# A mixture of experts on one core: the second layer's high and low weights side by side

**Profiler page.** The page is one execution under the profiler, slowest core; times in us unless marked ns, Lnnn a source line. Parts: engine busy times, 40 slices in busy tenths (PEclk is TensorE's granted clock), DMA queues, the critical chain, the costliest instruction groups (busy, mean ns, idle before and its releaser), DMA issues. The chain is left out here.

```text
span 1058.3 us, 26288 instructions
## 1 busy us (share of the span) xinstructions
PE 820.9 (78%) x7323; PEld 584.0 (55%) x7323; DVE 745.2 (70%) x2386; ACT 585.0 (55%) x1327; POOL 692.9 (65%) x944
## 2 busy tenths in 40 slices
PE   2898458888888888579978840479999999999761
PEld 1465337676667777435555530256666666666541
DVE  4599748888888888356777850467877776767872
ACT  2588624444444444265665420257777777777872
POOL 5788056777777777201677675637777777778795
PEclk9999759999999999679999975689999999999996
DMA  6971000000000000010232232325454555541672
GB/s 131 263 197 28 2 1 2 1 0 0 0 0 0 0 0 1 18 29 21 104 112 101 83 134 85 116 61 99 111 108 116 113 112 117 113 108 43 198 212 74
DMA packets 129403, 79.68 MB, mean 75 GB/s; under 512 B 87387, under 2 KB 122807, under 8 KB 129303
## 3 DMA queue, kind: packets, MB, share of 16 engines
q1 hardware_dynamic: 116186, 49.74, 19.2%
q0 software_dynamic: 12256, 28.66, 9.7%
q10 hardware_dynamic: 860, 0.08, 0.1%
HBM read 26.92 MB, written 32.83 MB: 56 GB/s over the span
## 5 line engine op out<-in xcount | busy, mean ns | idle before, releaser
L2072 PE MATMUL bank<-W,hT 128*128 (+1 forms) x1278 | 133.8, 250 | 32.6 <-ACT hT L2124 13.5
L2072 PEld LDWEIGHTS bank<-W,hT 128*128 128x128 f16 x1278 | 99.2, 98 | 79.8 <-issue 40.5
L2320 DVE BATCH_NORM_STATS2 est<-h 128x6 f32<-128x384 f32 x142 | 79.3, 558 | 81.7 <-ACT h L2116 81.0
L974 POOL TENSOR_TENSOR rn<-ms,neghalf 128x24 f32<-128x24 f32 x32 | 133.3, 4167 | 3.3 <-POOL ms L971 1.2
L1988 POOL DMA_INDIRECT y_tok<-y,dest_i x110 | 120.4, 1095 | 21.6 <-issue 21.6
L2059 PE MATMUL bank<-W,exT 128*128 (+1 forms) x590 | 119.9, 335 | 7.1 <-issue 4.0
L1376 POOL DMA_INDIRECT x_rows<-xp,slot_i x96 | 95.5, 995 | 34.7 <-issue 27.6
L2116 ACT ACTIVATE h<-bank 128x384 f32<-128x384 f32 x142 | 69.3, 488 | 50.6 <-PE bank L2059 49.5
L2124 ACT ACTIVATE hT<-bank 128x384 f16<-128x384 f16 x142 | 69.3, 488 | 41.1 <-PE bank L2092 33.7
L1495 PE MATMUL bank<-xnT,w 96*128 96x512 f16 x384 | 88.2, 389 | 2.0 <-ACT xnT L1468 2.0
L1984 POOL TENSOR_TENSOR ers<-eva,neghalf 128x1 f32<-128x1 f32 x142 | 81.3, 572 | 12.1 <-POOL eva L1976 0.5
(11 more groups left out here) (326 smaller groups left out, 1985.5 us busy)
## 6 DMA issues: line engine op xcount, KB each, us to landing
x1buf<-y_tok SPq DMA_DIRECT2D x32, 288.0 KB, 3.6
x_rows<-xp SPq DMA_DIRECT2D x8, 512.0 KB, 3.0
W<-in_L_ffn_fc_w SPq DMA_DIRECT2D x14, 288.0 KB, 6.6
out<-hbuf SPq DMA_DIRECT2D x32, 96.0 KB, 2.2
W<-in_L_ffn_fc_w SPq DMA_DIRECT2D x14, 192.0 KB, 4.6
W<-in_L_ffn_fc_w SPq DMA_DIRECT2D x28, 96.0 KB, 4.9
exT<-x_rows SPq DMA_TRANSPOSE x118
y_tok<-y,dest_i POOLq DMA_INDIRECT x110
```

The lines of the kernel that those rows point to most:

```text
L974: pool.tensor_tensor(rn[:], ms[:], v.neghalf[:, 0:NQ], ALU.pow).then_inc(s.a_rn, 1)
L2072: mm = pe.matmul(YP[m][:, 0:D], hT[:, m, a, c * P:(c + 1) * P], w[:, b, c, :], start=(j == 0 and c == 0), stop=(j == 2 and c == FK - 1))
L2320: dve.bn_stats(st[:, m, :], h[:, m, :]).then_inc(s.e_st, 1)
```

**Timings so far.**

| | before |
|---|---|
| median of 3 runs (lowest to highest) | 1057.88 us (1057.08 to 1059.85) |
| the profiled execution, its own time | 1060.04 us |
| its span | 1058.3 us |
| PE busy over the span | 820.9 us, 78% |
| VectorE (DVE) busy | 745.2 us, 70% |
| GpSimd (POOL) busy | 692.9 us, 65% |
| ScalarE (ACT) busy | 585.0 us, 55% |
| from 800 to 850 us, in the routed tiles: PE, DVE, ACT, POOL busy | 47.68, 35.01, 38.71, 38.96 us |
| PE's share of the chain that ended last | 24% of the span |

**Computes.**

```python
h = jnp.einsum('td,edh->eth', xf, fc1_w) + fc1_b[:, None, :]       # 192 -> 384
h = jax.nn.gelu(h, approximate=False)
mu = h.mean(-1, keepdims=True)
var = h.var(-1, keepdims=True)
h = (h - mu) * jax.lax.rsqrt(var + LN_EPS) * ln_w[:, None, :] + ln_b[:, None, :]
y = jnp.einsum('eth,ehd->etd', h, fc2_w) + fc2_b[:, None, :]       # 384 -> 192
out = jnp.einsum('te,etd->td', combine, y)
```

**Change tried.** The second layer of a tile is now, for each of three chunks of the 384 inputs, one product of the high half with high and low weights side by side (384 columns out), and one of the low half with the high weights, added to the first 192 columns. The bank thus holds two partial sums. ScalarE still scales the first out into `y`; VectorE then adds the second, scaled, to `y`, behind its statistics of that step. For shared tiles VectorE adds first one sum and then the other to `hbuf`. GpSimd's scatter and the reuse of the bank wait for VectorE (`e_yb`) where they waited for ScalarE (`e_ys`).

```diff
             else:
-                eng.wait_ge(s.e_ys, done(n - SHARED_FIRST))
+                eng.wait_ge(s.e_yb, done(n - SHARED_FIRST))
...
-                        pool.wait_ge(s.e_ys, kept)
+                        pool.wait_ge(s.e_yb, kept)
...
                     for c in range(FK):
-                        for j, (a, b) in enumerate(((0, 0), (1, 0), (0, 1))):
-                            mm = pe.matmul(YP[m][:, 0:D], hT[:, m, a, c * P:(c + 1) * P], w[:, b, c, :],
-                                           start=(j == 0 and c == 0), stop=(j == 2 and c == FK - 1))
+                        pe.matmul(YP[m][:, 0:2 * D], hT[:, m, 0, c * P:(c + 1) * P], w[:, :, c, :],
+                                  start=(c == 0), stop=(c == FK - 1), skip_group_check=True)
+                        mm = pe.matmul(YP[m][:, 0:D], hT[:, m, 1, c * P:(c + 1) * P], w[:, 0, c, :],
+                                       start=False, stop=(c == FK - 1), skip_group_check=True)
                     mm.then_inc(s.e_y, 1)
...
                     dve.scalar_tensor_tensor(v.hbuf[:, t, :], YP[k % 2][:, 0:D], rs[:, k:k + 1], v.hbuf[:, t, :],
+                                             ALU.mult, ALU.add).then_inc(s.e_half, 1)
+                    dve.wait_ge(s.e_half, done(t))
+                    dve.scalar_tensor_tensor(v.hbuf[:, t, :], YP[k % 2][:, D:2 * D], rs[:, k:k + 1], v.hbuf[:, t, :],
                                              ALU.mult, ALU.add).then_inc(s.e_ysh, 1)
...
                     dve.bn_aggr(mv[:, k % 4, :], st[:, m, :]).then_inc(s.e_mv, 1)
+                if tile(3) and not is_shared(tile(3)[0]):
+                    n, k, turn = tile(3)
+                    dve.wait_ge(s.e_ys, done(n - SHARED_FIRST))
+                    dve.scalar_tensor_tensor(y[:, k % 4, :], YP[k % 2][:, D:2 * D], rs[:, k % 4:k % 4 + 1], y[:, k % 4, :],
+                                             ALU.mult, ALU.add).then_inc(s.e_yb, 1)
                 if tile(3) and tile(3)[1] % 4 == 0 and not is_shared(tile(3)[0]):
                     destinations(*tile(3))
```

More of the change, by code:

```diff
@@ L1803, in experts @@
                  "e_ahead", "e_mT", "e_meta", "e_h", "e_gelu", "e_hi", "e_lo", "e_st",
-                 "e_mv", "e_va", "e_rs", "e_hT", "e_hTa", "e_hTv", "e_y", "e_ys", "e_ysh", "e_hot", "e_destf", "e_dest",
+                 "e_mv", "e_va", "e_rs", "e_hT", "e_hTa", "e_hTv", "e_y", "e_ys", "e_yb", "e_half", "e_ysh", "e_hot", "e_destf", "e_dest",
                  "e_out0", "e_out1", "e_out2", "e_out3",
@@ L1811, in experts @@
         c_in = (s.c_in0, s.c_in1, s.c_in2, s.c_in3, s.c_in4, s.c_in5, s.c_in6, s.c_in7)
-        own = dict(dve=(s.e_meta, s.e_lo, s.e_st, s.e_mv, s.e_hTv, s.e_ysh, s.e_hot, s.e_destf, s.e_dest, s.c_added),
+        own = dict(dve=(s.e_yb, s.e_half, s.e_meta, s.e_lo, s.e_st, s.e_mv, s.e_hTv, s.e_ysh, s.e_hot, s.e_destf, s.e_dest, s.c_added),
                    act=(s.e_gelu, s.e_hi, s.e_hTa, s.e_ys),
```

**Predicted.** The prediction took TensorE to set the pace in the steady routed tiles and GpSimd in the tail. Minus 3 for TensorE's products, plus 3 for steps with destinations and plus 2.5 for the last tiles gave 1060.5 us, range 1053 to 1069.

**Effect.** The kernel now needs 0.64% more time.

| | before | after |
|---|---|---|
| median (lowest to highest), 5 runs each | 1059.85 us (1057.08 to 1061.35) | 1066.91 us (1064.84 to 1068.44) |
| ratio, 95% interval | | 1.0064 (1.0046 to 1.0083) |
| profiled execution, its own time | 1060.04 us | 1066.91 us |
| its span | 1058.3 us | 1065.2 us |

A forecast was written before the change was run, and what follows sets the result against it.

The forecast's parts named there:

- slower as the likeliest of three outcomes: Whole kernel: chances given were faster 0.24, within 0.3% 0.30, slower 0.46.
- minus 3 for TensorE: Second layer of routed tiles: the new product group takes 0.75 us instead of 0.77, over 142 tiles at most 3 us.
- plus 5.5 for VectorE: VectorE's added operation: plus 3 us for steps with destinations, plus 2.5 us for the last shared tiles.
- 0.02 us saved a tile, at most 3 us: TensorE's second layer: same 1728 columns at the first layer's rate, 0.75 us instead of 0.77, over 142 tiles.
- strongest way to the other side: TensorE's sequencer, six instructions fewer a tile, runs ahead: 0.06 us a tile, 1052 us if VectorE's addition stays hidden; faster 0.24.
- the hT copy ends 0.24 us before the second layer starts, so most of a delay is taken up: Step with destinations: hT copy ends 853.96, second layer starts 854.20, absorbing most of some 0.15 us delay.
- 0.1 us for each step with destinations: Every fourth step, only 0.23 us idle on VectorE: 0.1 us charged for each of some 27 steps, 3 us.
- 2.5 us for the last tiles: Last shared tiles: 24 double additions times 0.4 us is 10 us, a quarter charged, since GpSimd paces that tail.
- idle 0.9 us in three steps of four: VectorE before its statistics: about 0.9 us idle holds the 400 ns addition in three steps of four.

**Why the prediction was right in its direction and wrong in its terms.**

The forecast was 1060.5 us in a range of 1053 to 1069, with slower as the likeliest of three outcomes; the measured time is 1066.91 us, 0.64% slower. The direction and the range held. The sum did not hold in its terms: minus 3 for TensorE and plus 5.5 for VectorE were forecast, about minus 11.5 and plus 19 were measured. Both terms were more than three times too small, and that the total still fell in the range is luck: their errors have opposite signs.

**The main cause.** VectorE's added operation of 408 ns a tile makes the kernel slower: with the new products and without the additions it took 1048.05 us, with them 1066.91, that is 18.9 us. The new products give back 11.5 of that (1048.05 against 1059.58 us for the kernel before). The difference is the measured loss of 7 us. Taken in the other order the two effects are smaller: VectorE's additions with the old narrow products took 1074.67 us, 15.1 more than before, and the new products then gave back 7.8.

| stretch, us | before | products alone | VectorE's part alone (nine narrow products) | the change |
|---|---|---|---|---|
| tiles 24 to 44 (bias pairs) | 49.73 | 47.89 | 54.58 | 54.09 |
| tiles 48 to 112 (steady) | 150.55 | 142.61 | 155.38 | 150.54 |

**The step that failed first: "0.02 us saved a tile, at most 3 us".** It counted columns and was right about them: nine products from their start to the start of the transposes took 0.77 us, the new group 0.74, on the mean over tiles 48 to 112. What it left out is TensorE's queue. The profile's page does not count register instructions as busy, but the records of the trace have them: each address of an expert's weights is one operation, 46 ns long, with about 120 ns from one to the next. Six of them take about as long as the nine products (6 times 0.124 us is 0.74), so the queue hardly gets ahead. Records of TensorE's queue in the kernel before (start us, ns, instruction, line), first the wait for VectorE's copy of hT, the transposed input of the second layer, then that layer:

```
853.766  235  EVENT_SEMAPHORE  1850
...
854.056   46  FUSED_REGOPS     2072
854.152   94  LDWEIGHTS        2072
854.180   46  FUSED_REGOPS     2072
...
854.486   46  FUSED_REGOPS     2072
...
854.610   46  FUSED_REGOPS     2072
...
854.734   46  FUSED_REGOPS     2072
...
854.858   51  EVENT_SEMAPHORE  2089
854.934   95  LDWEIGHTS        2092
```

and with the same nine products but three addresses:

```
854.761   46  FUSED_REGOPS     2072
...
854.885   46  FUSED_REGOPS     2072
...
855.009   46  FUSED_REGOPS     2072
...
855.133   51  EVENT_SEMAPHORE  2089
855.202   98  LDWEIGHTS        2072
...
855.532   98  LDWEIGHTS        2092
```

On the mean over tiles 48 to 112, the queue reaches the wait ahead of the transposes (line 2089) 0.14 us before they start in the kernel before, 0.47 us with nine products and three addresses, and 0.13 us with six products and six addresses. It uses the lead to work out the first layer's addresses: with three addresses the first of these operations comes 0.04 us ahead of the start of the transpose L2050, not 0.18 us behind it, and the mean gap from there to the start of the first layer fell from 0.28 to 0.15 us. Two runs that exchange products and addresses show it: nine narrow products with three addresses took 1047.80 us (0.9867 of the kernel before), six products with six addresses 1059.65 us (0.9985). The forecast's strongest way to the other side was this mechanism, an eased queue, but put down to fewer instructions and priced at 0.06 us a tile; it is 7.94 / 64 = 0.12 us a steady tile, and the count of products and loads is not what matters. The Trainium skill, Perfetto Trace Analysis, Sequencer Loop, says that a sequencer reads one instruction after another, pushes those for the engine into a queue and carries out control instructions itself; these records agree, if the address operations are such control instructions, with 124 ns from one to the next (854.486 to 854.610).

**The second step that failed: "the hT copy ends 0.24 us before the second layer starts, so most of a delay is taken up".** That was no slack. The record above shows the queue waiting until 854.00 for the copy that ended at 853.96; address, weight load and first product follow, and 854.20 is as early as it can be. In tiles 48 to 112 of the kernel before, no second-layer group starts less than 0.20 us after that copy, and 34 of 65 start within 0.26. So VectorE already stood on TensorE's path in about half of the steps, although TensorE seemed to wait for it hardly ever. It is not where the steady tiles lost their time, however: the mean gap from the start of the first layer to that of the second there is 1.00 us with the additions and 1.00 without them.

**Mis-sized, and on another path: 0.1 us for each step with destinations.** The forecast took the delay there for 0.15 us, called most of it taken up and still charged 0.1. In the steady tiles the additions cost 7.93 / 64 = 0.124 us a tile, or 0.50 us for each four tiles, and about 0.45 of it falls on the one step with destinations: there the gap between the start of the six transposes and that of L2050 is 0.65 us on the mean with the change, 0.34 with the products alone, and the next gap, to the first layer, 0.43 against 0.30. The delay reaches TensorE by VectorE's copy `xin`, whose end L2050 waits for, and not by the hT copy that the forecast looked at; `xin` comes behind the new addition and six operations for destinations. That the 94 routed additions outside the steps with bias pairs cost this was isolated by a run (142.69 us for these tiles without them); that it is the steps with destinations is read from the traces alone.

**Left out: the steps with bias pairs.** In 16 steps VectorE also adds a bias pair, 0.56 us long. The forecast did not look at them; the additions there cost 5.4 us (tiles 24 to 44 went from 54.09 to 48.67 us with these 16 taken out), and they hold most of the loss against the kernel before.

**Charged without need: 2.5 us for the last tiles.** From tile 118 to the last the kernel took 67.71 us before and 67.73 after; with the 24 double additions but without most routed ones it took 67.17, and without any addition 67.27, so they cost nothing there. That GpSimd paces the tail fits: in the chain from 985 us on, four of GpSimd's lines held 56% of the time in the kernel before.

The idle 0.9 us in three steps of four did take up the addition, as forecast: there the same two gaps of TensorE grew by less than 0.02 us. TensorE's busy share was a poor witness throughout: in the stretch from 850 to 900 us it is higher with the new products alone than before, while a tile takes 5% less. That window before, then with the products alone (us, then busy time and instructions of PE, PEld, DVE, ACT, POOL, granted clock, DMA):

```profile
850.00:900.00 50.00, 47.44 (x451) 32.66 (x450) 35.16 (x141) 38.74 (x86) 39.33 (x65) 1.00 0.54 115
850.00:900.00 50.00, 48.16 (x405) 30.49 (x405) 36.04 (x147) 40.63 (x91) 42.09 (x68) 1.00 0.58 120
```

The Trainium skill, Perfetto Trace Analysis, Identifying the Most-Contended Engine, warns of that: the busy share of matrix products is no good measure of how near a kernel is to the engine's peak, as they are pipelined. These windows agree.

**What to carry to other kernels.**

Where weights are picked by a register, count the distinct addresses that TensorE's queue has to work out a tile: six, 0.12 us apart, held the queue to the pace of its products here, and products that share an address saved more than fewer products did. Before work is moved to an engine that is "idle 30%", look at its fullest steps and at the smallest operation behind the new one that others wait for; a mean over all steps hides both. Before a gap between a producer's end and a consumer's start is called slack, compare it with the shortest such gap in the trace: 0.20 us here. And when a stretch seems untouched by a change of two parts, run each part alone: here plus 7.9 and minus 7.9 us, taken from the products alone, stood behind a difference of 0.01 us.

**What the runs showed of the hardware.**

Three register operations of 46 ns less a routed tile, 330 in all, were worth 11.5 us with the new products and 13.5 us with nine narrow ones (1047.80 against 1061.29 us), that is 35 to 41 ns each, somewhat less than their recorded length, although the profile has TensorE busy for 47.44 of 50 us. The widths of the products made no difference that these runs can tell: over tiles 48 to 112, nine products of 192 columns took 142.64 us and three of 384 with three of 192 took 142.61, each with three addresses.
